# Attention denominators: bf16 sums into four matmuls in place of folds, and GpSimd's adds held until the next queries are rotated

**Trace summary.** The page is one execution under the profiler, slowest core; times in us unless marked ns, Lnnn a source line. Parts: engine busy times, 40 slices in busy tenths (PEclk is TensorE's granted clock), DMA queues, the critical chain, the costliest instruction groups (busy, mean ns, idle before and its releaser), DMA issues.

```text
span 1592.7 us, 18498 instructions; the slowest of 8 cores (1588.7 to 1592.7 us)
## 1 busy us (share of the span) xinstructions
PE 1490.4 (94%) x6848; PEld 663.8 (42%) x6848; DVE 683.3 (43%) x690; ACT 426.6 (27%) x475; POOL 364.3 (23%) x315
## 2 busy tenths in 40 slices
PE   5899988888888889999999999999999999999997
PEld 2344333333333334554444444444444444444443
DVE  0244999999999963530310301302203103013047
ACT  0012766666676720451011010010010010110122
POOL 7001555554454540046010010100100100100000
PEclk9999999999999989999999999999999999999998
DMA  9940234110101197056266093191380570840613
GB/s 158 158 69 27 41 54 67 27 27 14 27 14 41 53 196 122 1 92 105 42 106 106 0 144 68 18 166 29 52 147 14 88 124 0 128 84 1 105 53 159
DMA packets 42391, 116.60 MB, mean 73 GB/s; under 512 B 4032, under 2 KB 16320, under 8 KB 41152
## 3 DMA queue, kind: packets, MB, share of 16 engines
q0 software_dynamic: 38128, 96.48, 38.8%
q1 hardware_dynamic: 4176, 18.94, 3.3%
HBM read 203.49 MB, written 8.39 MB: 133 GB/s over the span
## 4 chain that ended last, share of the span: by engine, by line
PE 72%; DVE 16%; issue 5%; ACT 2%; DMA 2%; POOL 1%; DVEq 0%; ACTq 0%; POOLq 0%
PE ps L316 25%; PE ps L300 24%; PE ps L252 7%; DVE accD L448 4%; PE ps L287 3%; DVE rb L415 3%; DVE qr L418 3%; PE ps L144 3%; PE ps L148 3%; PE ps L202 3%; PE ps L187 2%; DMA wks<-wk 2%; PE ps L226 2%; ACT P L336 2%; DVE rb L416 1%
## 5 line engine op out<-in xcount | busy, mean ns | idle before, releaser
L513 DVE TENSOR_TENSOR r<-r,ps 128x1024 f32<-128x1024 f32 x128 | 156.1, 1220 | 692.9 <-PE ps L316 692.9
L316 PE MATMUL ps<-w1s,dg 128*128 128x512 bf16 x2048 | 444.3, 379 | 1.1 <-DVE r L513 0.9
L300 PE MATMUL ps<-x1T,w0s 128*128 128x512 bf16 x1792 | 387.9, 379 | 0.0
L316 PEld LDWEIGHTS ps<-w1s,dg 128*128 128x128 bf16 x2048 | 199.8, 98 | 244.3 <-issue 3.9
L336 ACT ACTIVATE P<-ps 128x1024 bf16<-128x1024 f32 x256 | 260.9, 1022 | 148.7 <-PE ps L202 114.1
L300 PEld LDWEIGHTS ps<-x1T,w0s 128*128 128x128 bf16 x1792 | 175.2, 98 | 211.6
L382 ACT ACTIVATE dg<-ps,b0fm 128x1024 bf16<-128x1024 f32 x56 | 62.3, 1113 | 711.6 <-PE ps L300 711.6
L226 PE MATMUL ps<-P,kv 128*128 128x512 bf16 x512 | 156.3, 388 | 52.6 <-DVE att L459 51.5
L202 PE MATMUL ps<-qr,kv 128*128 128x512 bf16 x512 | 155.7, 387 | 13.9 <-DVE qr L418 12.2
L448 DVE TENSOR_TENSOR accD<-accD,P 128x1024 f32<-128x1024 f32 x96 | 154.9, 1614 | 8.9 <-ACT P L336 2.4
L187 PE MATMUL ps<-xq,wqs 128*128 128x512 bf16 x512 | 153.1, 386 | 0.0
(11 more groups left out here) (63 smaller groups left out, 920.9 us busy)
## 6 DMA issues: line engine op xcount, KB each, us to landing
w0s<-w POOLq DMA_DIRECT2D x64, 512.0 KB, 14.6
w1s<-w POOLq DMA_DIRECT2D x64, 512.0 KB, 18.1
wqs<-wq POOLq DMA_DIRECT2D x16, 512.0 KB, 5.2
r<-xn SPq DMA_DIRECT2D x8, 1024.0 KB, 7.7
out<-r SPq DMA_DIRECT2D x16, 512.0 KB, 2.9
xo<-xT POOLq DMA_DIRECT2D x8, 512.0 KB, 54.0
woA<-wo POOLq DMA_DIRECT2D x16, 256.0 KB, 6.1
woB<-wo POOLq DMA_DIRECT2D x8, 512.0 KB, 15.3
```

The lines of the kernel that those rows point to most:

```text
L300: mm = T.matmul(bank(2 * (c % 2) + hq), w0s[c][:, dc, :], x1T[:, dc, hq * B:(hq + 1) * B], start=dc == 0, stop=dc == DC - 1)
L316: mm = T.matmul(bank(4 + 2 * dh + nb), dg[c][:, t * 128:(t + 1) * 128], w1s[c][:, o:o + B], start=c == 0, stop=c == NCK - 1)
L513: DV.tensor_add(half, half, PT[2 + dh].ap()).then_inc(f2_add, 1)
```

**Timings so far.**

| what | value |
|---|---|
| time, median of 3 | 1595.98 us (lowest 1594.92) |
| the profiled execution | 1594.22 us, span of its slowest core 1592.7 us |
| busy over the whole span | TensorE 94%, VectorE 43%, ScalarE 27%, GpSimd 23% |
| one unit, from one VectorE fold (498.89 us) to the next (512.32 us) | 13.43 us |
| first and last GpSimd fold of the 32 units | start at 158.9 and 573.6 us |
| TensorE waiting for `normalise`, 200 to 660 us | 49.2 us in 27 waits, the longest 2.1 us |
| one matmul of 128x512 among others of its kind, as a pair | a pair each 0.43 us |
| granted clock of TensorE, by core | 0.984 to 0.991 |

**Computes.**

```python
Qr = _apply_rope(Q, positions)
scores = jnp.einsum('bhqd,bhkd->bhqk', Qr, Kr) / HEAD_DIM ** 0.5
weights = jax.nn.softmax(scores, axis=-1)
out = jnp.einsum('bhqk,bhkd->bhqd', weights, V_rep)
```

**Patch.** VectorE's fold and GpSimd's fold are gone. The last add of a unit on each of the two engines writes a bf16 tile of 128x1024 (`sumD`, `sumP`, two buffers each) instead of the fp32 accumulator, and `den` takes the four halves with four matmuls instead of two. GpSimd's first add of a unit also waits until VectorE has rotated the queries of the next unit.

```diff
         def den(u):
             e.wait_ge(r_cp, min(16 + u + 3, 16 + NU))
             o = bank(6 + u % 2)
-            e.wait_ge(dfold, u + 1)
-            T.matmul(o, ones.ap(), foldD[u % 2].ap(), start=True, stop=False)
-            e.wait_ge(pfold, u + 1)
-            T.matmul(o, ones.ap(), foldP[u % 2].ap(), start=False, stop=True).then_inc(den_mm, 1)
+            e.wait_ge(dadd, 4 * u + 4)
+            T.matmul(o, ones.ap(), sumD[u % 2][:, 0:B], start=True, stop=False)
+            T.matmul(o, ones.ap(), sumD[u % 2][:, B:2 * B], start=False, stop=False)
+            e.wait_ge(padd, 2 * u + 2)
+            T.matmul(o, ones.ap(), sumP[u % 2][:, 0:B], start=False, stop=False)
+            T.matmul(o, ones.ap(), sumP[u % 2][:, B:2 * B], start=False, stop=True).then_inc(den_mm, 1)
...
         def add(u, n, a, b, need):
             e.wait_ge(expd, need)
-            if n:
+            if u or n:
                 e.wait_ge(dadd, 4 * u + n)
-            elif u:
-                e.wait_ge(dfold, u)
-            DV.tensor_add(accD.ap(), a, b).then_inc(dadd, 1)
-
-        def fold(u):
-            e.wait_ge(dadd, 4 * (u + 1))
-            if u >= 2:
+            if n == 3 and u >= 2:
                 e.wait_ge(den_mm, u - 1)
-            DV.tensor_add(foldD[u % 2].ap(), accD[:, 0:B], accD[:, B:2 * B]).then_inc(dfold, 1)
+            DV.tensor_add(sumD[u % 2].ap() if n == 3 else accD.ap(), a, b).then_inc(dadd, 1)
...
                 add(u - 1, 3, accD.ap(), P[7].ap(), 8 * u)
-                fold(u - 1)
             if u + 1 < NU:
                 rope_q(u + 1)
...
             e.wait_ge(expd, 8 * u + 4)
             if u:
-                e.wait_ge(pfold, u)
+                e.wait_ge(padd, 2 * u)
+            if u + 1 < NU:
+                e.wait_ge(rope, 4 * (16 + u + 2))
             GP.tensor_add(accP.ap(), P[1].ap(), P[3].ap()).then_inc(padd, 1)
             e.wait_ge(expd, 8 * u + 6)
             e.wait_ge(padd, 2 * u + 1)
-            GP.tensor_add(accP.ap(), accP.ap(), P[5].ap()).then_inc(padd, 1)
-            e.wait_ge(padd, 2 * u + 2)
             if u >= 2:
                 e.wait_ge(den_mm, u - 1)
-            GP.tensor_add(foldP[u % 2].ap(), accP[:, 0:B], accP[:, B:2 * B]).then_inc(pfold, 1)
+            GP.tensor_add(sumP[u % 2].ap(), accP.ap(), P[5].ap()).then_inc(padd, 1)
```

More of the change, by code:

```diff
@@ L79, in build_program @@
     accD, accP = at("accD", [128, 2 * B], F32, 80), at("accP", [128, 2 * B], F32, 84)
-    foldD = [at(f"foldD{i}", [128, B], BF16, 88 + i) for i in range(2)]
-    foldP = [at(f"foldP{i}", [128, B], BF16, 90 + i) for i in range(2)]
+    sumD = [at(f"sumD{i}", [128, 2 * B], BF16, 88 + 2 * i) for i in range(2)]
+    sumP = [at(f"sumP{i}", [128, 2 * B], BF16, 92 + 2 * i) for i in range(2)]
     kv = at("kv", [128, G, 2, S], BF16, 96)
@@ L124, in build_program @@
     q_mm, st_mm, expd, av_mm = sem("q_mm"), sem("st_mm"), sem("expd"), sem("av_mm")
-    dadd, padd, dfold, pfold = sem("dadd"), sem("padd"), sem("dfold"), sem("pfold")
+    dadd, padd = sem("dadd"), sem("padd")
     den_mm, lnd_s, rden_s, norm = sem("den_mm"), sem("lnd_s"), sem("rden_s"), sem("norm")
@@ L474, in dve @@
         add(NU - 1, 3, accD.ap(), P[7].ap(), 8 * NU)
-        fold(NU - 1)
         normalise(NU - 1)
@@ L593, in sp @@
             if t == 5:
-                e.wait_ge(dfold, NU)
-                e.wait_ge(pfold, NU)
+                e.wait_ge(dadd, 4 * NU)
+                e.wait_ge(padd, 2 * NU)
             SY.dma_start(out=r[t].ap(), in_=xn[t * 128:(t + 1) * 128, :]).then_inc(d_r[t], 16)
```

**Outcome.** The edit saved 3.6% of the run time.

The changed kernel took 1537.62 us (median of 4, 1536.94 to 1538.45); the kernel before, measured beside it, 1595.74 us. The ratio is 0.9638, 95% interval 0.9619 to 0.9657: 58 us less, just outside the low end of the forecast range (1538). Medians are over all executions, ratios and intervals over the fast ones alone (one of the four of the kernel before was slow, 1805.81 us), so a ratio is not always the quotient of two medians.

The account below looks back on a forecast made before the run. VectorE was taken to bound the attention units: about 4.4 us per unit removed, about 4 us less 1 us given back, net near 1.4 us; over some 31 units 43 us, so 1554 us, between 1538 and 1573 us.

Parts of the forecast that it names:

- VectorE bounds attention: In the attention units VectorE, busy 76.19 of 80 us, sets the pace, a unit taking about 13.4 us.
- two-operand instructions of the two engines take turns: VectorE waits for GpSimd where they overlap: L415 takes 2.27 us beside GpSimd's add, 0.42 us without it.
- What the change removes: Per unit, VectorE's fold (0.69 us, gap 0.17) and rotation waits of 1.85 and 1.75 us: about 4.4 us.
- What it gives back: GpSimd's two adds fall between VectorE's three accumulations, each waiting about 2.1 us: about 4 us less 1 us.
- The strongest way to the other side: GpSimd adds cost VectorE 2.2 us each, the later hits `normalise`, TensorE restarts late: unit 13 us or more, near 1583 us.
- TensorE's floor: In an attention unit, two more matmuls (0.43 us) raise TensorE's least time to about 11.2 us, close below but not in charge.

**Why the direction was right and the size too small.**

The main cause of the 58 us is that two folds are gone from VectorE's chain, which sets the pace of the 32 attention units: VectorE's own, and GpSimd's, for which VectorE had to wait. With the folds removed and GpSimd not held back the kernel already took 1540.49 us, against 1597.59 us for the kernel before beside it; the other half of the change, the wait for the rotation, added 0.02 us per unit to that.

- **That VectorE bounds attention** was right. It was busy 76.19 of 80 us before and 76.75 after. TensorE was busier still after the change (78.76 us), but with two of the four denominator matmuls left out the kernel still took 1539.45 us, and TensorE merely waited 0.43 us longer per unit.
- **That two-operand instructions of the two engines take turns** was right. Halving the width of GpSimd's two adds, with VectorE's instructions untouched, took VectorE's busy time from 76.75 to 57.91 us of 80 and the kernel to 1525.44 us. The Trainium skill, "SBUF — State Buffer", section "Who interferes with whom", says that a VectorE instruction with two inputs in SBUF contends with a GpSimd instruction that reads SBUF, that the port pair they share is an exclusive lock, and that the order of issue decides which of the two is blocked. This case agrees: VectorE's accumulation keeps 1.22 us when it comes first while GpSimd's add goes from 2.12 to 2.97 us, and the rotation's addition of 0.43 us takes 2.17 when GpSimd comes first. The same section excepts VectorE instructions with at most one SBUF input, outside the modes that use two ports; `normalise`, which reads PSUM and SBUF, took 0.68 us beside GpSimd's fold and away from it.
- **What the change removes**, about 4.4 us per unit by the forecast, was right: 0.87 us for VectorE's fold with its gap (12.43 against 11.56 us with that fold put back alone) and 3.6 us of waits in the rotation.
- **What it gives back** was mis-sized, and this is the step that failed. The forecast took about 4 us for GpSimd's two adds in their new place, 2.1 us each after their recorded length, less 1 us for the wait on GpSimd's fold, which goes: 3 us. Measured, it was 2.62 us: the stretch from the first accumulation to `normalise` grew from 4.66 us (505.67 to 510.33) to 7.28 us (304.85 to 312.13). Unhindered it takes about 3.75 us by an estimate from starts that lie 1.31 us apart twice and 1.13 us once, and 3.79 us (223.52 to 227.31) in a unit of the kernel before in which GpSimd's fold fell into the rotation instead. By the estimate, GpSimd cost 0.91 us there before and 3.53 us after. An add of 2.12 us thus costs VectorE about 1.77 us. Of the 0.35 us between these, 0.11 us passes while VectorE stands between two instructions (306.07 to 306.18); the rest is open. The forecast had this number: its own waits in the rotation were 1.85 and 1.75 us, for the same two adds. It used one price for what leaves and a higher one for what comes back.
- **With one price the sum closes.** The moved adds cancel (3.60 us out, 3.53 in); what remains is 0.87 us for VectorE's fold and 0.91 us for the wait on GpSimd's: 1.85 us by these terms, 1.87 measured (13.43 to 11.56), times 31 units 58 us. The forecast's 1.4 us made 43, and so 1553 us (it wrote 1554). The 0.91 us for GpSimd's fold is read from the trace; no run put that fold back alone.
- **The wait for the rotation** has a worth of its own only with the folds in place: alone it took the unit from 13.43 to 12.90 us (1579.67 us), because GpSimd's fold then fell beside `normalise`, which does not need the turn. The fold still cost 0.47 us there (12.90 against 12.43 us without it), and nothing once it was removed.
- **The strongest way to the other side** was a unit of 13 us or more, with GpSimd's later add landing on `normalise`. It did not come: that add ended at 311.12 us, and `normalise` started at 312.13 us, behind one more accumulation, and took 0.68 us.
- **TensorE's floor** of about 11.2 us was right: with GpSimd's adds halved the unit was 11.23 us, with TensorE busy 80.00 of 80. The changed kernel stands 0.33 us above it.

**What to carry to other kernels.**

When two engines take turns, shifting one's work to another place on the other's chain saves next to nothing (0.02 us per unit here) unless it lands beside an instruction that does not need the turn; count the work of both engines as one chain and take instructions out of it. Price a wait by what it cost the engine that waited in the same trace, not by the record of the instruction that held it, and use the same price for waits that leave and waits that return. Work put on an engine with slack in return (here two matmuls, 0.43 us per unit on TensorE) costs nothing until that engine's own floor, which is 11.23 us here.

**What the hardware showed beyond that.**

In the changed kernel the turn alternates: the pair of accumulations, with one GpSimd add before each, takes 6.03 us in nearly every unit, and neither engine got two turns in a row there. Whether the turn is passed on as such, or goes to the engine that has waited longer, the runs do not separate: each engine's next add needs its last one, and GpSimd's second add is issued 0.20 us or more after its first has ended. The wait also goes against GpSimd: its fold of 128x512 took 1.26 us at least and 2.34 us as a median of 32 before, when VectorE's accumulation of 1.2 us had started with it.
